# Two-layer kernel: expert results laid out by token, weighted sums on three engines, token rows and identity products placed earlier

## What was changed

It does the following.

- `y_dram` has eight rows for each token, result k of token n in row `8 * (1024 + n) + k + 1`, so that a pick is one run of 6 KB per token. The exponent step of the one-hot products doubles so that k can be cut out with a shift; DVE puts both parts together (`drow`, `dchoice`).
- The sequence's picks are no longer summed by DVE alone for tiles 0 to 3: DVE adds picks 1 to 3 to the shared output (`half_sums`), ACT scales picks 4 to 6 (`choice_parts`), PE adds both by identity products in PSUM (`choice_sums`), DVE multiplies by the gate and adds to `X2` in pairs of tiles (`gated_sums`). Tiles 4 to 7 keep `combine`.
- The weights of picks 4 to 6 are formed before the expert loop, in three operations over all tiles.
- SP issues picks ahead of the `X2` loads, with the picks of tiles 0 and 1 in halves.
- ACT's conversions of weights (`w1h`, `convh`) no longer wait for the last scatter. The Hadamard products move from before `transposes(4)` to both sides of the first part of `conv(0)`; their copies on ACT move likewise. `w1l` is formed after the layer norm.
- `token_rows(1)` moves ahead of `shared_in(0, ...)` on PE and ahead of `shared_silu(0)` on ACT; `inverse_root(4)` on POOL moves ahead of the wait for the shared output.
- Before the second sequence's `project`, PE waits for the last denominators and does 20 identity products into a free bank (`keep_busy`).

```diff
-    y_dram = nc.dram_tensor("y_dram", ((TOPK + 1) * B * S, C), F32, kind="Internal").ap()
+    y_dram = nc.dram_tensor("y_dram", (2 * Y_ROWS * B * S, C), F32, kind="Internal").ap()
...
+            def pick(t, ks=range(TOPK), landed=None):
+                rows = y_dram[Y_ROWS * B * S:, :].rearrange("(t p k) c -> t p (k c)", p=P, k=Y_ROWS)
+                dst = yg[t % YG][:, ks[0]:ks[-1] + 1, :].rearrange("p k c -> p (k c)")
+                sp_.dma_start(dst, rows[t, :, (1 + ks[0]) * C:(2 + ks[-1]) * C]).then_inc(landed or yg_in[t % YG], 16)
+            for i in range(4):
+                sp_.wait_ge(y_out[i], 16 * last_q + 16)
+            for t in range(2):
+                pick(t, range(TOPK // 2), yg_half[t])
+            for t in range(2):
+                pick(t, range(TOPK // 2, TOPK))
+            for t in range(2, YG):
+                pick(t)
             for b in range(B):
                 half = slice(b * TB * C, (b + 1) * TB * C)
-                sp_.dma_start(X2.rearrange("p t c -> p (t c)")[:, half], x1_dram[:, half]).then_inc(x1_in, 16)
-            def pick(t):
-                src = y_dram.rearrange("(k t p) c -> t p k c", k=TOPK + 1, p=P)[t, :, 1:TOPK + 1, :]
-                sp_.dma_start(yg[t % YG], src).then_inc(yg_in[t % YG], 16)
-            for i in range(4):
-                sp_.wait_ge(y_out[i], 16 * last_q + 16)
-            for t in range(YG):
-                pick(t)
+                sp_.dma_start(X2.rearrange("p t c -> p (t c)")[:, half], x1_dram[:, half]).then_inc(x1_in[b], 16)
...
+                if b:
+                    pe.wait_ge(sig_ready, CT * B)
+                    pe.wait_ge(den_ready, CT * B)
+                    keep_busy(20, bank[7][:, 0:P])
                 pe.wait_ge(yT_ready, CT * (b + 1))
                 project(b, RES_BANKS[b])
...
+            token_rows(1)
             pe.wait_ge(sh_in, 32)
             pe.wait_ge(x_done, B)
             shared_in(0, range(2))
-            token_rows(1)
...
+            def choice_sums(t):
+                dst = bank[t // 2][:, (t % 2) * C:(t % 2 + 1) * C]
+                pe.wait_ge(part_ready, t + 1)
+                for k in range(TOPK // 2, TOPK):
+                    pe.matmul(dst, ident, yg[t][:, k, :], start=(t % 2 == 0 and k == TOPK // 2), stop=False, skip_group_check=True)
+                pe.wait_ge(acc_ready, t + 1)
+                pe.matmul(dst, ident, shared_y[:, t, :], start=False, stop=True, skip_group_check=True).then_inc(csum_done, 1)
+            for t in range(TB):
+                choice_sums(t)
             pe.wait_ge(shhid_ready, 2 * SHT)
-            shared_out(1, (0, 1), range(TB))
...
+            shared_out(1, (2, 3), range(TB))
...
-            transposes(4, 0, (shy_ready, 2))
+            transposes(4, 0, (comb_done, TB))
             hidden1(0)
-            conv(0, range(RT))
-            transposes(5, 1, (hT_whole, CT))
+            pe.wait_ge(f2_in, 32)
+            pe.wait_ge(hT_whole, CT)
+            hadamard(range(HT // 2))
+            conv(0, range(1))
+            pe.wait_ge(had_ready, 2)
+            hadamard(range(HT // 2, HT))
+            conv(0, range(1, RT))
+            transposes(5, 1, (had_ready, 4))
...
+            def choice_parts(t):
+                act.wait_ge(yg_in[t], 16)
+                for k in range(TOPK // 2, TOPK):
+                    ins = act.activation(yg[t][:, k, :], yg[t][:, k, :], ACT.Copy, scale=wk[:, t, k:k + 1])
+                ins.then_inc(part_ready, 1)
+            act.wait_ge(wk_ready, 1)
+            shared_silu(1, ms=range(2))
+            choice_parts(0)
+            choice_parts(1)
+            shared_silu(1, ms=range(2, SHT))
+            choice_parts(2)
+            choice_parts(3)
...
-            for i in range(4):
-                act.wait_ge(y_out[i], 16 * last_q + 16)
             weight_high(w1h, w1w, (w1_in, 16), w1_high)
...
+            step(tt(eq, pos[:, :, :].unsqueeze(2).to_broadcast(shape), ptop[:, :, upper].unsqueeze(3).to_broadcast(shape), ALU.is_equal))
+            settle()
+            step(tt(eq, eq, scores[:, :, :].unsqueeze(2).to_broadcast(shape), ALU.mult))
+            settle()
+            dve.tensor_reduce(wk[:, :, upper], eq, AX.X, ALU.add).then_inc(wk_ready, 1)
...
+            half_sums(range(2))
+            shared_hidden(1, range(1, SHT))
+            half_sums(range(2, TB))
+            gated_sums(range(2))
+            gated_sums(range(2, TB))
             layer_norm(4, x2, stats_done=True)
+            weight_low(w1l, w1w, w1h, (w1_high, 1), w1_low)
```

More of the change, by code:

```diff
@@ L91 @@
 OUT_BANKS = (6, 7)
+Y_ROWS = 8
 LN2_BANKS = (5, 7), (0, 1)
@@ L778, in _, with hadamard @@
             shared_in(1, range(2 * SHT))
-            pe.wait_ge(shhid_ready, 2 * SHT)
-            shared_out(1, (0, 1), range(TB))
[L782 to L787, removed]
+            def choice_sums(t):
[7 more added lines that the diff above has]
+                choice_sums(t)
+            pe.wait_ge(shhid_ready, 2 * SHT)
+            shared_out(1, (2, 3), range(TB))
+            def hadamard(hs_):
+                for h in hs_:
+                    mm = pe.matmul(bank[h // 2 % 2][:, (h % 2) * C:(h % 2 + 1) * C],
+                                   con[:, K_HAD:K_HAD + P], f2w[:, h, :], start=True, stop=True)
+                    if h % 2:
+                        mm.then_inc(had_done, 1)
             def products(*groups):
@@ L1071, in _, with shared_silu @@
             keep_x(1)
-            def shared_silu(b, extra=None):
-                for m in range(SHT):
+            token_rows(1)
+            def shared_silu(b, extra=None, ms=range(SHT)):
+                for m in ms:
                     n = SHT * b + m
@@ L1144, in _, with hadamard_copies @@
             step(act.activation(sp[:, 3, :], sp[:, 2, :], ACT.Ln, bias=1.0))
[L1146 to L1149, removed]
+            for i in range(4):
+                act.wait_ge(y_out[i], 16 * last_q + 16)
+            shared_copy(1, (2, 3))
+            def hadamard_copies(parts):
+                for i in parts:
+                    act.wait_ge(had_done, i + 1)
+                    act.activation(f2t[:, 2 * i:2 * i + 2, :].rearrange("p h c -> p (h c)"), bank[i % 2][:, :], ACT.Copy)\
+                       .then_inc(had_ready, 1)
             def recur_hidden(b):
@@ L1317, in _ @@
             pool.wait_ge(pads_ready, 1)
-            for n in range(4, 8):
+            for n in range(5, 8):
                 inverse_root(n)
@@ L1673, in _ @@
             settle()
+            shape = [P, NT, TOPK // 2, E]
+            upper = slice(TOPK // 2, TOPK)
+            eq = norm[:, TB:NT, :].rearrange("p t c -> p (t c)")[:, 0:NT * TOPK // 2 * E]
+            eq = eq.rearrange("p (t k e) -> p t k e", t=NT, k=TOPK // 2)
+            step(tt(eq, pos[:, :, :].unsqueeze(2).to_broadcast(shape), ptop[:, :, upper].unsqueeze(3).to_broadcast(shape), ALU.is_equal))
+            settle()
+            step(tt(eq, eq, scores[:, :, :].unsqueeze(2).to_broadcast(shape), ALU.mult))
+            settle()
+            dve.tensor_reduce(wk[:, :, upper], eq, AX.X, ALU.add).then_inc(wk_ready, 1)
+            dve.wait_ge(wk_ready, 1)
             last_q = load_last(dve)
@@ L1738, in combine, with half_sums, gated_sums @@
                 dve.wait_ge(comb_done, ts[-1] + 1)
+            def half_sums(ts):
+                last = {}
+                for k in range(TOPK // 2):
+                    for t in ts:
+                        acc = shared_y[:, t, :]
+                        if k == 0:
+                            dve.wait_ge(*((yg_half[t], 16) if t < 2 else (yg_in[t], 16)))
+                        else:
+                            settle(last[t])
+                        ins = stt(acc, yg[t][:, k, :], wk[:, t, k:k + 1], acc, ALU.mult, ALU.add)
+                        if k < TOPK // 2 - 1:
+                            last[t] = step(ins)
+                        else:
+                            ins.then_inc(acc_ready, 1)
+            def gated_sums(ts):
+                pair = slice(ts[0], ts[-1] + 1)
+                dve.wait_ge(csum_done, ts[-1] + 1)
+                step(tt(shared_y[:, pair, :], bank[ts[0] // 2][:, :].rearrange("p (t c) -> p t c", t=2),
+                        gb0[:, 0, :].unsqueeze(1).to_broadcast([P, 2, C]), ALU.mult))
+                settle()
+                dve.wait_ge(x1_in[0], 16)
+                tt(X2[:, pair, :], X2[:, pair, :], shared_y[:, pair, :], ALU.add).then_inc(comb_done, 2)
+                dve.wait_ge(comb_done, ts[-1] + 1)
+                for t in ts:
+                    norm_stats(t, x2)
             def gated_input(b):
```

60 lines of the change are left out of this document (28 added, 32 removed).

## The program it belongs to

```python
    scores = jax.nn.sigmoid(xf @ w_router)
    sfc = scores + corr_bias
    # four of eight groups by the sum of their two best; six best experts in them
    _, topk_idx = jax.lax.top_k(masked, TOPK)
    topk_w = jnp.take_along_axis(scores, topk_idx, axis=1)
    combine = jnp.zeros((T, E)).at[jnp.arange(T)[:, None], topk_idx].add(topk_w)
    eo = jnp.einsum('etm,emh->eth', silu(g) * u, down_w)      # g, u: gate and up of each expert
    routed = jnp.einsum('te,eth->th', combine, eo)
    shared = silu(xf @ sh_gate_w) * (xf @ sh_up_w) @ sh_down_w
    x = x + gb * (routed + shared)
```

## Where the time went without the edit

| | us |
|---|---|
| median of 3 runs (466.08 to 469.88) | 469.3 |
| the profiled execution, its own time | 467.43 |
| span of its instructions | 465.6 |

### Its profile

The page is one execution under the profiler, slowest core; times in us unless marked ns, Lnnn a source line. Parts: engine busy times, 40 slices in busy tenths (PEclk is TensorE's granted clock), DMA queues, the critical chain, the costliest instruction groups (busy, mean ns, idle before and its releaser), DMA issues. The chain is left out here.

```text
span 465.6 us, 6142 instructions
## 1 busy us (share of the span) xinstructions
PE 411.7 (88%) x1911; PEld 301.5 (65%) x1912; DVE 303.2 (65%) x733; ACT 199.2 (43%) x351; POOL 122.3 (26%) x137
## 2 busy tenths in 40 slices
PE   6898748887899999999998798289899998998997
PEld 6452337445577777777776536267578786897787
DVE  3899996779244444444443479879865988885442
ACT  2487944433222322322322132474398458822430
POOL 1000001001677777777777301100000000000000
PEclk9989888799799999999999888789999999999999
DMA  7977662286233333333337267720600000000101
GB/s 264 418 335 164 153 164 79 91 335 274 85 103 101 102 101 101 101 102 100 109 109 263 79 246 281 235 84 1 203 1 0 1 1 0 1 0 1 45 3 45
DMA packets 22042, 56.86 MB, mean 122 GB/s; under 512 B 3200, under 2 KB 13186, under 8 KB 21028
## 3 DMA queue, kind: packets, MB, share of 16 engines
q1 hardware_dynamic: 16596, 41.77, 26.6%
q0 software_dynamic: 5424, 14.82, 10.1%
HBM read 46.08 MB, written 10.50 MB: 122 GB/s over the span
## 5 line engine op out<-in xcount | busy, mean ns | idle before, releaser
L705 PE MATMUL bank<-arena,tile_mem 128*128 x224 | 76.7, 466 | 0.0
L1278 POOL DMA_INDIRECT tile_mem<-h_dram,gidx x57 | 55.5, 974 | 54.0 <-DVE gidx L1639 36.7
L1655 DVE TENSOR_TENSOR tile_mem<-tile_mem,bank 128x176 f32<-128x176 f32 x56 | 18.9, 338 | 66.7 <-ACT tile_mem L1110 66.7
L1285 POOL DMA_INDIRECT y_dram<-norm,didx x56 | 55.3, 988 | 24.5 <-issue 13.1
L1266 POOL TENSOR_TENSOR rstd<-ve,mhalf 128x4 f32<-128x4 f32 x8 | 8.1, 1013 | 196.3 <-DVE ve L1400 196.3
L721 PE MATMUL bank<-arena,tile_mem 88*128 x224 | 57.7, 379 | 0.8 <-DVE tile_mem L1650 0.8
L721 PEld LDWEIGHTS bank<-arena,tile_mem 88*128 88x128 f32 x224 | 42.3, 189 | 15.8 <-issue 1.1
L801 PE MATMUL bank<-x_r,f_r 128*128 128x512 f32 x192 | 45.1, 394 | 2.2 <-DVE x_r L1801 2.1
L705 PEld LDWEIGHTS bank<-arena,tile_mem 128*128 128x128 f32 x224 | 38.7, 193 | 12.1 <-issue 0.5
L1105 ACT ACTIVATE tile_mem<-bank 128x256 f32<-128x256 f32 x57 | 21.9, 384 | 51.2 <-PE bank L698 51.2
L801 PEld LDWEIGHTS bank<-x_r,f_r 128*128 128x128 f32 x192 | 35.8, 188 | 11.0 <-issue 2.1
(11 more groups left out here) (265 smaller groups left out, 696.0 us busy)
## 6 DMA issues: line engine op xcount, KB each, us to landing
arena<-w_gu SPq DMA_DIRECT2D x3, 2112.0 KB, 13.3
arena<-y_dram SPq DMA_DIRECT2D x8, 768.0 KB, 5.5
arena<-w_dn SPq DMA_DIRECT2D x4, 1408.0 KB
arena<-w_gu SPq DMA_DIRECT2D x2, 2464.0 KB, 20.5
arena<-w_f SPq DMA_DIRECT2D x6, 512.0 KB, 7.5
arena<-w_conv SPq DMA_DIRECT2D x5, 320.0 KB, 5.8
arena<-wmod SPq DMA_DIRECT2D x3, 512.0 KB, 9.3
arena<-wmod SPq DMA_DIRECT2D x2, 768.0 KB, 10.6
```

The lines of the kernel that those rows point to most:

```text
L705: mm = pe.matmul(bank[2 + r % 2][:, 0:2 * M], xgT[r % 2][:, k * P:(k + 1) * P], gu[:, bass.ds(e[k], 2 * M)], start=(k == 0), stop=(k == CT ...
L1278: pool.indirect_dma_start(out=xg[j % 4], out_offset=None, in_=h2_dram, in_offset=bass.IndirectOffsetOnAxis(ap=gidx[:, j:j + 1].bitcast(U32 ...
L1285: pool.indirect_dma_start(out=y_dram, out_offset=bass.IndirectOffsetOnAxis(ap=didx[:, j:j + 1].bitcast(U32), axis=0), in_=yt[j % 4], in_of ...
```

## On the chip

Change in run time: -2.5%.

The changed kernel takes **456.38 us** in the median (454.5 to 457.26, 10 runs); the kernel before, run beside it, 467.64 (466.08 to 471.01, 10 runs). The ratio is 0.9746, 95% interval 0.972 to 0.9772: faster by 11.3 us. The profiled executions lie further apart, 13.3 us: 454.09 us after (span 452.3) against 467.43 (465.6). The one of after was quicker than all ten timed runs; the last two experiments show which stretches differ between executions of one program.

The account below looks back on a forecast made before the run. PE was taken as bound by late inputs, then low clock, at the attention's end and the seam behind the loop. Gains of 2.1 + 0.9 + 7.2 = 10.2 us gave 457.2 or 459.1, forecast 458 us, range 453 to 465.

Parts of the forecast that it names:

- Identity products: Before the second projection: they hold the clock, projection 3.62 instead of 6.34 us, normalisation 2.1 us earlier.
- Rival (b): Second projection: identity products don't hold the clock or end late, 460 to 462.5 us; 15%.
- Token rows: Routing: second half's transposes move into a 1.44 us PE hole, so the rank product comes 0.87 us earlier.
- rival (a): First shared products: moved transposes keep the clock up, 6.59 becomes 3.8 us, giving 455 us; 12%.
- Ahead of the loop: Before the expert loop: DVE's added pick-weight and row-number operations hide in its 5.37 us idle, at zero.
- Sums: Behind the loop: four tiles of PE sums take 7.2 us without waiting, one to four us in hand per pick.
- Seam: Behind the expert loop: earlier picks, split sums and moved Hadamard products together gain 7.2 us.
- Rival (c): Seam behind the loop: short PE groups with waits fall to the low clock, 461 to 464 us; 13%.
- Residual loads: Loop's end: with X2 loads behind the picks, the last scatter lands in 2.4 us instead of 6.7.
- rival (e): Loop's end: late scatter landing isn't due to the loads, PE waits some 2 us, 460 us; 7%.
- 6 KB runs: Picks behind the loop: the longer runs buy nothing by themselves.
- Rival (d): Expert loop: scatters to rows 8 KB apart land fourfold slower and stall DVE, 13 us, 471 us; 3%.

Follow-up runs that it names:

- the last two experiments: Changed kernel with early pad copies and identity products in five waits, 452.43 us; the changed kernel unedited, run again beside it, 455.15 us.
- both back: Changed kernel without the 20 identity products and with token_rows(1) back behind two shared products: 461.23 us, ratio 0.9859.
- pads early: Changed kernel with GpSimd's pad copies, except those of one view, issued right behind the last scatter: 457.42 us, ratio 0.9797.

## Afterwards

### Why the prediction was right, and where it was not

The forecast was 458.0 us, 453 to 465; 456.38 came. The sum of 10.2 us stands against 11.3 in the medians and 13.3 in the profiled executions: 5.2 in attention and routing, for which it had 3.0, and 8.3 in the seam, for which it had 7.2.

- **Identity products**: 40 records at the upper clock, 63.13 to 67.83 us, the projection 3.72 us from 68.43: as worked out. The normalisation came 2.5 us earlier (75.10 for 77.63), 2.3 counted from the projection's start, where 2.1 was forecast. Rival (b) is out. But two of four executions without these products were as fast as with them, so what they give differs from one execution to the next.
- **Token rows**: the hole held them. But the two terms, 2.1 and 0.87, were added as if independent, and the pair is worth 5.3 in the traces. This is the term that was mis-sized: the 1.8 us of interaction go with rival (a), the clock in the shared products (twelve records in 5.39 us, before 6.59 and 1.88), to which I gave 12%. It came about with a shorter low stretch on transposes and token rows ahead of them. The objection that I raised against it, that the clock fell behind such a row before, was true and no obstacle.
- **Ahead of the loop**: three operations of 0.95 to 1.02 us, all hidden; DVE still waits 1.87 us before its first loop product, of the 5.37 in the earlier trace rows.
- **Sums**: PE passed through all four tiles without a wait, 273.33 to 280.24 us, 6.9 in all (7.2 forecast). The lead of one to four us on every pick was thinner than that: in three other traces (residual loads ahead, both back, runs of 1 KB) PE waits 0.25 to 0.49 us once. The run with sums on DVE alone puts 7.4 us on this split together with the new order of DVE's sums.
- **Seam, 7.2 forecast, 8.3 measured**: the shared products took 12.26 us where I kept 13.39, the output 5.36 where I wrote 5.8; against that the convolution waited 0.70 us for the pads, which the sum left out. That the shared products were shorter is luck: the same 24 records took 10.56 to 13.32 us in the runs of this code. Rival (c) did not happen here: clock 1.00 in 267 to 318 us.
- **Residual loads**: 2.77 us from the scatter's issue to the picks, 2.4 forecast. The reason was half right: the loads explain 2.2 of 3.7 us, and what the rest is stays open, as rival (e) had it for the whole. I had also read the 6.7 us, the longest landing in the earlier trace rows, as the last scatter's; that one landed after 6.4, and a longest one of 7.2 is still there in after, where the last lands after 2.7. What the move is worth in time is not told apart from the spread of the seam.
- **6 KB runs**: nothing by themselves, as 456.01 us with runs of 1 KB shows, to within the spread. **Rival (d)**: scatters 8 KB apart land in 2.5 us in the median, before 2.4; out.

### What to carry to other kernels

In these traces the low-clock spells stood behind waits of PE. Filling one left a shorter spell further on, filling two more took that one away: fill one, see where the next begins, and don't add up two edits that act on the same stage, since in these traces 2.7 and 0.8 made 5.3. Filler must fit the wait in which it stands: 7 products in waits of together 1.9 us gave 1.1 us, while of 14 ahead of the loop and 5 behind it no gain could be measured. Since one program differs by a microsecond or two between executions at several places, a part of that size needs a second trace of the unchanged program. Spreading a sum over three engines and starting it between DVE's other work paid 7.4 us, in a place where PE had nothing else to do; of the layout and the order of loads around it no gain in time is shown.

### What was not expected of the hardware

GpSimd's pad copies of 3 elements took up to 5.65 us beside DVE's TENSOR_TENSOR operations of 285.85 to 291.20 us, and at most 0.45 us beside the SCALAR_TENSOR_TENSOR operations in the kernel before. The Trainium skill, SBUF — State Buffer (SBUF: two separate sides), describes a port pair that the two engines share and that one holds for a whole instruction, a DVE operation with two inputs in SBUF included. The rows agree with a block, but it lasted longer than any one DVE instruction (3.48 us at most), and both kinds of DVE operation have two inputs in SBUF. Nor did TENSOR_TENSOR as such do it: beside the ones of 0.43 us that write f32, and not fp32r, the copies of pads early took at most 0.40 us. What decides was not tried.

The clock differs between executions of one program at three places: at the late gather of the loop, at the first shared products behind it and at the last stage's first products. The Trainium skill, TensorE: Matmul & The Clock Gate (HAM oscillation — how this bites in real kernels), tells of waits for data that let the clock fall, so that the next group starts at the low clock. The rows at 247 us agree: 1.35 or 2.55 us for the same four records, after waits of 1.55 and 1.92 us. The last stage shows that the wait alone does not settle it: after 1.92 us in both, the 95 records took 22.14 us in one execution of the changed kernel and 23.73 in the other.
